# Expert weights split by a pace from a scan instead of at each expert's first two blocks

**Profiler page.** One profiled execution on the slowest core, in us unless ns is written; L12 is line 12 of the kernel. 1 busy time (PEld: TensorE's weight loads), 2 busy tenths in 40 slices (PEclk: granted clock), 3 DMA queues, 4 the chain that ended last, 5 costly groups with the idle time before them and its releaser, 6 DMA issues.

```text
span 695.1 us, 12592 instructions
## 1 busy us (share of the span) xinstructions
PE 550.1 (79%) x2950; PEld 395.5 (57%) x2966; DVE 410.0 (59%) x855; ACT 273.0 (39%) x501; POOL 229.0 (33%) x335
## 2 busy tenths in 40 slices
PE   4687889889867877877977695279999999899930
PEld 3364556555434655655755484167777677677720
DVE  5546765776523788786678778654434535523215
ACT  3234443343421354443244413044544546533313
POOL 1012332233211133323033567414444434444322
PEclk9678999999778698887969897689999999999975
DMA  7025065424555497622100145757767777655566
GB/s 250 16 70 196 19 224 210 157 73 190 210 199 204 162 370 287 241 94 85 79 1 1 64 181 213 277 177 182 200 130 168 217 161 202 158 105 103 115 163 231
DMA packets 50519, 111.00 MB, mean 160 GB/s; under 512 B 7474, under 2 KB 9140, under 8 KB 48820
## 3 DMA queue, kind: packets, MB, share of 16 engines
q1 hardware_dynamic: 40724, 72.83, 29.7%
q0 software_dynamic: 9760, 37.75, 21.3%
HBM read 44.22 MB, written 66.08 MB: 159 GB/s over the span
## 4 chain that ended last, share of the span: by engine, by line
PE 56%; DVE 13%; issue 9%; DMA 6%; ACT 6%; POOL 5%; ACTq 2%; DVEq 1%; SPq 1%; POOLq 0%
PE pair L469 8%; PE pair L470 7%; PE pair L471 7%; POOL dispatched L1822 3%; PE pair L700 3%; PE qkv_ps L469 2%; PE out_a L469 2%; PE qkv_ps L471 2%; PE pair L880 2%; PE qkv_ps L470 2%; PE pair L547 2%; DMA qT<-maxT 2%; DVE neg_max L986 2%; ACT probs L1510 2%; PE pair L521 2%
## 5 line engine op out<-in xcount | busy, mean ns | idle before, releaser
L1868 POOL DMA_INDIRECT sums<-y_sb,slot_rows x38 | 62.0, 1633 | 69.3 <-ACT y_sb L1713 56.9
L469 PE MATMUL pair<-w_lo,xsT_hi 128*128 (+1 forms) x160 | 68.9, 431 | 5.0 <-DVE xsT_lo L1411 4.5
L1761 POOL TENSOR_SCALAR_AFFINE_SELECT probs<-probs 128x1024 f32<-128x1024 f32 x32 | 35.0, 1095 | 104.3 <-ACT probs L1510 104.3
L470 PE MATMUL pair<-w_hi,xsT_lo 128*128 (+1 forms) x160 | 64.6, 404 | 0.0
L471 PE MATMUL pair<-w_hi,xsT_hi 128*128 (+1 forms) x160 | 64.6, 404 | 0.0
L1787 POOL TENSOR_TENSOR xprob<-xprob,xrec 128x512 f32<-128x512 f32 x32 | 33.5, 1050 | 90.2 <-DVE xrec L1130 90.1
L986 DVE TENSOR_REDUCE neg_max<-pair 128x8 f32<-128x1024 f32 x32 | 39.1, 1222 | 35.1 <-PE pair L525 35.1
L1348 DVE TENSOR_TENSOR w_lo<-w_raw,w_hi (+1 forms) x72 | 45.1, 685 | 10.0 <-ACT w_hi L1644 9.4
L1424 DVE TENSOR_TENSOR zT_lo<-pair,zT_hi 128x256 fp32r<-128x256 f32 x39 | 16.6, 425 | 56.1 <-ACT zT_hi L1706 56.1
L1510 ACT ACTIVATE probs<-pair 128x1024 f32<-128x1024 f32 x32 | 33.0, 1030 | 33.1 <-PE pair L547 32.9
L1418 DVE TENSOR_TENSOR z<-silu_g,pair 128x256 f32<-128x256 f32 x39 | 16.4, 419 | 48.9 <-ACT silu_g L1700 48.9
(11 more groups left out here) (334 smaller groups left out, 1420.6 us busy)
## 6 DMA issues: line engine op xcount, KB each, us to landing
dispatched<-blank SPq DMA_DIRECT2D x145, 272.0 KB, 3.8
w_raw<-in_experts POOLq DMA_DIRECT2D x11, 1536.0 KB, 7.7
xs_in<-dispatched SPq DMA_DIRECT2D x41, 272.0 KB, 3.4
x<-sums SPq DMA_DIRECT2D x16, 256.0 KB, 5.3
sums<-blank SPq DMA_DIRECT2D x10, 256.0 KB, 3.3
xT<-in_xT SPq DMA_DIRECT2D x8, 256.0 KB, 3.6
x_in<-in_x SPq DMA_DIRECT2D x8, 256.0 KB, 3.0
ctxT<-in_ctxT SPq DMA_DIRECT2D x8, 256.0 KB, 2.9
```

What stands on the lines that cost most here:

```text
L469: pe.matmul(out, stat_hi, mov_lo, start=start, stop=False)
L470: pe.matmul(out, stat_lo, mov_hi, start=False, stop=False)
L1761: pool.affine_select(out=pr, in_=pr, pattern=[[0, 2 * REP], [1, 128]], compare_op=ALU.is_ge, fill=0.0, base=0, channel_multiplier=-1).then ...
L1868: pool.indirect_dma_start(acc_dram[q], bass.IndirectOffsetOnAxis(ap=slot_rows[q][:, 0:1], axis=0), y_sb[q][:], None, compute_op=ALU.add).t ...
```

**Starting point.**

| what | value |
|---|---|
| median of 3 runs (lowest, highest) | 699.45 us (693.15, 702.81) |
| the profiled execution's own time; its span | 696.73 us; 695.1 us |
| PE, DVE, ACT, POOL busy over the span | 79%, 59%, 39%, 33% |
| w_hi cast, ScalarE, L1644 | 72 of 623 ns |
| w_lo subtraction, VectorE, L1348 | 72 of 685 ns |
| load of an expert's weights, L1817 | 1536 KB each |
| 605 to 640 us | PE busy 35.00 us, 168 matmuls, granted clock 1.00 |
| 530 to 560 us | PE busy 28.27 us, 129 matmuls, granted clock 0.94 |
| 580 to 605 us | PE busy 21.91 us, 96 matmuls, granted clock 0.93 |

**Computes.**

```python
scores = jax.nn.sigmoid(x @ gate_w.T) + bias           # 1024 tokens, 16 experts
topk_w, topk_idx = jax.lax.top_k(scores, 4)
topk_w = topk_w / (jnp.sum(topk_w, axis=-1, keepdims=True) + 1e-20)
cw = jnp.sum(jax.nn.one_hot(topk_idx, 16) * topk_w[..., None], axis=1)
g = jnp.einsum('th,eih->eti', x, Wg)                   # 512 -> 256
u = jnp.einsum('th,eih->eti', x, Wu)
zw = jax.nn.silu(g) * u * cw.T[:, :, None]
out = jnp.einsum('eti,ehi->th', zw, Wd)                # 256 -> 512
out = out + jax.nn.silu(x @ Sg.T) * (x @ Su.T) @ Sd.T
```

**Change tried.** The tables get one row more. For each step, row 3 now first holds a limit (twice the number of experts up to three beyond the expert of the slot two steps back, less the step) and row 9 a need (the same up to the expert of the slot two steps ahead). A scan along the steps, minimum with the limit and then maximum with the need, turns them into the number of halves of experts that have been split after each step; its differences tell whether a step splits no half, one or two. The two words of a step name the half, and the loop body computes buffer and chunk from it. The load order and TensorE's program are as before.

```diff
--- before.py
+++ after.py
@@ -57,10 +57,10 @@
 SURE_STEPS = TOKENS * TOPK // SLOT + 1
 NT = 64
 SETS = 4
-COLS = 10
+COLS = 11
 HB = B // 2
 WCH = KC + FC
-EARLY, LATE = range(WCH // 2), range(WCH // 2, WCH)
+PART = WCH // 2
 EPS = 1e-5
 MASKED = -1e30
 
@@ -204,7 +204,7 @@
         passed = sb("passed_experts", [128, NE]); passed_n = sb("passed_n", [128, NE]); over_rounds = sb("over_rounds", [128, len(range(SETS, NE, SETS))])
         in_use = sb("in_use", [128, NE]); used_to = sb("used_to", [128, NE]); last_used = sb("last_used", [128, 1])
         work = sb("work", [128, 8]); col = sb("col", [128, COLS])
-        tab_f = sb("tab_f", [1, NT + 1]); tab = sb("tab", [1, COLS, NT], I32);
+        tab_f = sb("tab_f", [1, NT + 1]); paced = sb("paced", [1, NT + 1]); ahead_by = sb("ahead_by", [1, NT]); part_no = sb("part_no", [1, NT]); words = sb("words", [1, 2, NT]); tab = sb("tab", [1, COLS, NT], I32);
         stored_f = sb("stored_f", [1, 2]); stored = sb("stored", [1, 2], I32)
         slot_weight = sb("slot_weight", [128, NT]); slot_id = sb("slot_id", [128, NT])
         slot_rows = [sb(f"slot_rows{q}", [128, 1], I32) for q in (0, 1)]
@@ -1287,16 +1287,16 @@
                 link(dve.scalar_tensor_tensor(out=work[:, 0:1], in0=work[:, 0:1], scalar=float(REGION), in1=work[:, 2:3], op0=ALU.mult, op1=ALU.add))
                 link(dve.tensor_scalar(column(2), work[:, 0:1], float(IDLE_ROW), None, ALU.min))
 
-                link(dve.tensor_scalar(work[:, 0:1], work[:, 1:2], 1.0, None, ALU.is_equal))
                 link(dve.tensor_scalar(work[:, 1:2], work[:, 1:2], 0.0, None, ALU.is_equal))
-                link(dve.tensor_scalar(passed[:], slots_to[:], slot_no[:, 0:1], 1.0, ALU.subtract, ALU.is_equal))
-                link(dve.tensor_tensor(passed[:], passed[:], in_use[:], ALU.mult))
-                link(dve.tensor_reduce(work[:, 2:3], passed[:], AX.X, ALU.add))
-                link(dve.scalar_tensor_tensor(out=work[:, 0:1], in0=work[:, 1:2], scalar=work[:, 2:3], in1=work[:, 0:1], op0=ALU.mult, op1=ALU.add))
-                link(dve.scalar_tensor_tensor(out=work[:, 2:3], in0=column(0), scalar=1.0, in1=last_used[:], op0=ALU.add, op1=ALU.is_lt))
                 link(dve.tensor_copy(work[:, 4:5], work[:, 1:2]))
-                link(dve.tensor_tensor(col[:, 9:10], work[:, 0:1], work[:, 2:3], ALU.mult))
-                link(dve.tensor_tensor(work[:, 1:2], work[:, 1:2], work[:, 2:3], ALU.mult))
+                for i, shift, most in ((3, -2.0, SETS - 1.0), (9, 2.0, 0.0)):
+                    link(dve.tensor_scalar(work[:, 2:3], slot_no[:], shift, None, ALU.add))
+                    link(dve.tensor_scalar(passed[:], slots_to[:], work[:, 2:3], None, ALU.is_le))
+                    total(work[:, 2:3], in_use)
+                    link(dve.scalar_tensor_tensor(out=work[:, 2:3], in0=work[:, 2:3], scalar=most, in1=last_used[:], op0=ALU.add, op1=ALU.min))
+                    link(dve.tensor_scalar(work[:, 2:3], work[:, 2:3], 2.0, 2.0, ALU.mult, ALU.add))
+                    link(dve.tensor_tensor(column(i), work[:, 2:3], slot_no[:], ALU.subtract))
+                link(dve.tensor_copy(column(10), slot_no[:]))
 
                 link(dve.tensor_tensor(work[:, 3:4], slots_to[:, NE - 1:NE], slot_no[:], ALU.subtract))
                 link(dve.tensor_scalar(work[:, 3:4], work[:, 3:4], 1.0, 2.0, ALU.add, ALU.min))
@@ -1307,12 +1307,6 @@
                 link(dve.tensor_scalar(over_rounds[:], rounds[:], column(0), None, ALU.is_le))
                 link(dve.tensor_reduce(work[:, 3:4], over_rounds[:], AX.X, ALU.add))
                 link(dve.scalar_tensor_tensor(out=column(1), in0=work[:, 3:4], scalar=-float(SETS), in1=column(0), op0=ALU.mult, op1=ALU.add))
-                link(dve.tensor_scalar(work[:, 3:4], column(1), float(SETS - 2), -float(SETS), ALU.is_ge, ALU.mult))
-                link(dve.scalar_tensor_tensor(out=work[:, 2:3], in0=column(1), scalar=2.0, in1=work[:, 3:4], op0=ALU.add, op1=ALU.add))
-
-                link(dve.scalar_tensor_tensor(out=work[:, 3:4], in0=column(0), scalar=4.0, in1=work[:, 2:3], op0=ALU.mult, op1=ALU.add))
-                link(dve.scalar_tensor_tensor(out=column(9), in0=work[:, 3:4], scalar=4.0, in1=column(9), op0=ALU.add, op1=ALU.mult))
-                link(dve.scalar_tensor_tensor(out=column(3), in0=work[:, 3:4], scalar=4.0, in1=work[:, 1:2], op0=ALU.add, op1=ALU.mult))
                 link(dve.tensor_scalar(work[:, 5:6], column(0), float(SETS - 1), None, ALU.add))
                 link(dve.tensor_scalar(passed[:], used_to[:], work[:, 5:6], None, ALU.is_le))
                 total(work[:, 0:1])
@@ -1333,11 +1327,23 @@
                 link(dve.tensor_reduce(stored_f[:], qkv_ps[0:1, 6 * NT:7 * NT].rearrange("o (t q) -> o q t", q=2), AX.X, ALU.add))
                 dve.tensor_copy(stored[:], stored_f[:])
 
+                def row(i):
+                    return qkv_ps[0:1, NT * i:NT * (i + 1)]
+
+                link(dve.memset(paced[:], 2.0 * 2 + 1))
+                link(dve.tensor_copy(ahead_by[:], row(9)))
+                link(dve.tensor_tensor_scan(paced[:, 1:], row(3), ahead_by[:], 2.0 * 2 + 1, ALU.min, ALU.max))
+                link(dve.tensor_tensor(ahead_by[:], paced[:, 1:], paced[:, 0:NT], ALU.subtract))
+                link(dve.scalar_tensor_tensor(out=part_no[:], in0=paced[:, 0:NT], scalar=-1.0, in1=row(10), op0=ALU.add, op1=ALU.add))
+                for i in (0, 1):
+                    link(dve.scalar_tensor_tensor(out=words[:, i], in0=ahead_by[:], scalar=float(i), in1=part_no[:], op0=ALU.is_ge, op1=ALU.mult))
                 link(dve.memset(tab_f[:], 0.0))
                 link(dve.tensor_copy(tab_f[:, 1:], qkv_ps[0:1, NT:2 * NT]))
                 link(dve.scalar_tensor_tensor(out=tab_f[:, 0:NT - 1], in0=qkv_ps[0:1, 1:NT], scalar=4.0, in1=tab_f[:, 0:NT - 1], op0=ALU.mult, op1=ALU.add))
                 dve.tensor_copy(tab[:, 0], tab_f[:, 0:NT])
-                dve.tensor_copy(tab[:, 1:], qkv_ps[0:1, NT:COLS * NT].rearrange("o (i t) -> o i t", t=NT)).then_inc(tables_ready, 1)
+                link(dve.tensor_copy(tab[:, 1:], qkv_ps[0:1, NT:COLS * NT].rearrange("o (i t) -> o i t", t=NT)))
+                dve.tensor_copy(tab[:, 3], words[:, 0])
+                dve.tensor_copy(tab[:, 9], words[:, 1]).then_inc(tables_ready, 1)
 
             def split_low(buf, hi_sem, lo_sem, have, chunks=range(WCH)):
                 for c in chunks:
@@ -1424,11 +1430,17 @@
                 dve.tensor_tensor(zT_lo[:].rearrange("f c s -> f (c s)"), turn[1][:, 0:FF], zT_hi[:].rearrange("f c s -> f (c s)").bitcast(F32),
                                   ALU.subtract).then_inc(zT_lo_ready, 1)
 
-            def next_expert_low(t, word, chunks):
+            def next_part_low(word, more):
 
                 with dve.If(word > 0):
-                    k, buf = (word >> 2) - 1, (word % 4).with_bounds(min_val=0, max_val=SETS - 1)
-                    split_low(buf, w_hi_ready, w_lo_ready, (k + 2) * WCH, chunks)
+                    part = word + more
+                    buf = ((part >> 1) % 4).with_bounds(min_val=0, max_val=SETS - 1)
+                    for i in range(PART):
+                        c = ((part % 2) * PART + i).with_bounds(min_val=0, max_val=WCH - 1)
+                        dve.wait_ge(w_hi_ready, part * PART + i + 1)
+                        dve.sem_inc(held)
+                        hi, lo, raw = (w[:, bass.ds(buf, 1), bass.ds(c, 1)].rearrange("k o c n -> k (o c n)") for w in (w_hi, w_lo, w_raw))
+                        dve.tensor_tensor(lo, raw, hi.bitcast(F32), ALU.subtract).then_inc(w_lo_ready, 1)
 
             split_low(1, w_hi_ready, w_lo_ready, WCH)
             slot_x_low(0, 0)
@@ -1436,11 +1448,11 @@
             def step(t, q):
                 slot_z(t, q)
                 slot_x_low(t + 1, 1 - q)
-                early = dve.value_load(tab[0:1, 3, bass.ds(t, 1)], min_val=0, max_val=4 * NE)
-                late = dve.value_load(tab[0:1, 9, bass.ds(t, 1)], min_val=0, max_val=4 * NE)
+                one = dve.value_load(tab[0:1, 3, bass.ds(t, 1)], min_val=0, max_val=2 * NE)
+                two = dve.value_load(tab[0:1, 9, bass.ds(t, 1)], min_val=0, max_val=2 * NE)
                 slot_z_low(t)
-                next_expert_low(t, early, EARLY)
-                next_expert_low(t, late, LATE)
+                next_part_low(one, 0)
+                next_part_low(two, 1)
 
             slot_steps(dve, step, 1)
 
@@ -1712,25 +1724,29 @@
                     act.wait_ge(y_added[q], 8 * (t - q))
                 act.activation(y_sb[q][:], (out_a, out_b)[q][:], ACT.Copy, scale=slot_weight[:, bass.ds(t, 1)]).then_inc(y_copied, 1)
 
-            def next_expert_high(t, word, chunks):
+            def next_part_high(word, more):
 
                 with act.If(word > 0):
-                    k, buf = (word >> 2) - 1, (word % 4).with_bounds(min_val=0, max_val=SETS - 1)
-                    act.wait_ge(w_in, k * 16 + 64)
```

(16 more changed lines are left out.)

**Forecast.** TensorE was taken as the expert loop's limit, 5.02 us per slot of 128 rows. 699.45 - 8.75 (3.56 + 5.19, the two excesses), with the longer tables costing nothing, gave 690.7 us, range 685 to 698.

**Outcome.** The kernel now needs 0.6% more time.

| | before | after |
|---|---|---|
| median (lowest, highest), 20 runs each | 699.26 us (692.83, 706.31) | 701.97 us (697.82, 706.47) |
| ratio to before, 95% interval | | 1.006 (1.0033 to 1.0087) |
| profiled execution: span | 695.1 us | 696.7 us |
| start of the last scatter issue | 441.29 us | 442.66 us |
| first turn of slot 0 | 450.69 us | 454.33 us |

The kernel became 0.6% slower. The silu is a slot's activation on ScalarE; one starts in each step. One execution each is profiled, and the last scatter issue, which ends stages that the change does not touch, starts anywhere from 441.3 to 450.0 us in the eight traces of this study; times inside a trace are therefore taken from the last scatter issue on.

The account below looks back on a forecast made before the run.

Parts of the forecast that it names:

- 3.9 us of slack: Start: tables end at 440.52, first slot's load goes out at 444.43, so longer tables were to cost nothing at the end.
- The longer chain: Table building before the loop: about eleven more VectorE operations of 0.2 us, some 2.5 us.
- The loop's saving: Expert loop: both excesses at experts of one slot should nearly go, 8.75 us in all.
- The two stalls at experts of one slot: Bursts of two halves in one step delay TensorE: 3.56 us over two slots, 5.19 over three; both should nearly go.
- the 5.19 us: Excess of three slots between 585.20 and 605.45, 20.25 us against 3 x 5.02, through a weight load of 8.59 us.
- The rival of the prediction: Loop: register chunk index costs 20 halves 0.4 us each, plus several 1 us load waits: 703 us or slower; no separate chance.

**Why the prediction was wrong.**

**The main cause of the measured outcome.** The kernel is 0.6% slower because the new scan stands ahead of the signal that the tables are ready. The signal comes 3.8 us later (444.32 instead of 440.52), of which 1.4 us is the whole execution running later and 2.4 the longer chain; GpSimd then sends the third expert's 1.5 MB 0.5 us ahead of slot 0's rows instead of 2.95 us, and the rows take 7.73 us to land instead of 5.12. From the last scatter issue to the first slot's silu that made 19.80 us instead of 17.08. Those 2.72 us are more than the 2.25 us by which the loop became shorter in the same two traces, and the old loop's 202.46 us there was a long one: against the 200.98 us of another trace with the old pace the loop saved 0.8, which leaves about 2 of the 2.7 us between the medians, an estimate from these traces. The scan's block added alone to the old kernel, with its results unread, gave 701.87 us, ratio 1.0044 (1.0015 to 1.0073). Moved behind the signal, with all of the new pace kept, it gave 696.35 us, ratio 0.9975 (0.9942 to 1.0008), where the whole change had 1.006 (1.0033 to 1.0087). So the place of the scan is shown to decide; how much of the total the row transfer alone is worth is not, since with the third expert's load held back the start was shorter but the loop longer, and the kernel took 699.96 us.

**The step that gave the wrong sign.** "3.9 us of slack, so nothing reaches the end, though the third expert's load starts later". The longer chain was sized well, 2.5 us against 2.4. But the slack was read for one only of the engines that wait for the tables, SyncE, and there it held: the row load was sent 3.80 us after the last scatter issue, before the change 4.14. GpSimd had next to none. In the traces with late tables its load went out 1.6 to 1.8 us after they ended. Before, that would have allowed it at 440.52 + 1.7 = 442.2, an estimate from those traces, and it went out at 442.48, right behind the last scatter issue. Its load starting later was noted and priced at nothing, while it is 1536 KB on the same transfer engines. With that load held until the rows had landed, they took 2.67 us, and the first turn followed 448.67 - (445.86 + 2.67) = 0.14 us behind them although the tables were as late, so no other wait for the tables holds it up there. In the seven traces in which the weights were sent ahead, the rows took longest where the lead was short: 7.73, 7.31 and 7.36 us at a lead of 0.50, 0.49 and 0.83 us; 5.65 and 5.91 at 2.19 and 2.71; 5.12 and 4.83 at 2.95 and 2.96. The Trainium skill, "DMA: Bandwidth & Descriptors", section "Issuing engines are not separate DMA queues", says that transfers started by SyncE and by GpSimd run on the same 16 engines and interleave; the traces agree, 7.73 us beside the weights and 2.67 without them.

**The step that failed by most.** The loop's saving was put at 8.75 us and measured 2.25, 6.5 of the 11.3 us by which the forecast of 690.7 missed 701.97. Its mechanism was right, its size was not. The two stalls at experts of one slot were to go, 3.56 + 5.19 = 8.75 us. They did: steps 16-17 and 24-26 fell from 3.56 and 5.27 us over the steady pace to 0.09 and 0.85. The loop as a whole, however, became only 2.25 us shorter, 202.46 to 200.21. Two things were missed. First, another wait came to light: where two loads follow each other, GpSimd waits 5.35 us for the first to land and holds a scatter-add back, and ScalarE then waits 4.01 us for its output buffer. That gave 2.80 us back in the next three steps. Before, GpSimd waited 4.10 us at this place as well, but ScalarE's longest wait for that buffer was 1.7 us; that the stall on the splits had hidden it is read from the traces and not shown by a run. With the scatter-add put first those steps fell from 3.41 to 0.99 us over, but the loads behind it came later and took longer, and the kernel took 705.99 us, so that this wait cannot be taken away by the order alone. Second, the 5.19 us was one execution's: with the old pace the same place cost 2.24 us in another trace, where the loop took 200.98. Against that trace the new pace's loops of 200.21 and, with the scan moved, 199.16 us are only 0.8 and 1.8 us shorter.

**The rival of the prediction**, a half costs 0.4 us more in a step without room because its chunk is a register, is not borne out, although its 703 us lies near the measured time. Three casts took 1.67 us in either kernel and a subtraction 687 ns on average over the loop in either. ScalarE's step had room, too: with one half its five operations add up to 0.38 + 0.59 + 0.69 + 0.37 + 1.67 = 3.70 us of 5.02. And moving the halves one step later, with the same registers, left 0.84 us in the eight steps that had held 2.60.

**Open.** The medians of the change and of the kernel with the scan moved differ by 5.6 us. Their profiled executions differ by 5.3 us, 696.7 and 691.4: 1.05 us ahead of the last scatter issue, in stages that are the same in both, 2.42 from there to the first slot's silu, 1.05 in the loop and 0.8 behind it. Whether the first and the last of these belong to the code or to the executions is not known. Whether the new pace with the scan moved beats the old kernel is open too, as 0.9942 to 1.0008 reaches 1. How much of the 2.11 us in steps 8 to 15 belongs to the new pace, which has four halves there where the old had two, and how much to one execution, was not settled: with the same halves in the same steps they were 2.60, 1.87 and 1.27 us over in three traces.

**What to carry to other kernels.**

Before a signal is moved later, list every engine that waits for it and what each sends next: slack measured at one of them says nothing of the others, and a large transfer that slips by 2.5 us can land on a small one that everything waits for. A stall that is removed is worth its length less the next wait behind it, and its length should be read in more than one execution; look, in the same steps, at which other engine was late without being charged for it. Tables for a later loop can be signalled in parts, the ones that start transfers first.

**What the runs showed of the hardware.**

A row load of 272 KB landed in 2.67 us with no weight load beside it and in 7.3 to 7.7 us when 1.5 MB had been sent 0.5 to 0.8 us earlier. Where a scatter-add was sent ahead of a weight load inside the loop, the load went out 2.6 us later (5.46 us after the step's silu instead of 2.88) and took 10.43 us to land, against at most 8.1 in the same kernel with the load sent first; the splits one or two steps on then waited 2.3 to 3.2 us for it. A scan over 64 elements on one partition took 0.28 us, no more than the slowest elementwise operation beside it (0.21 to 0.28 us).
